# Gelu's result in 32-bit SBUF buffers, and second products three tiles behind the first

### Which function is being tuned?

```python
top_w, top_i = jax.lax.top_k(xf @ Wg + bg, 2)
top_w = jax.nn.softmax(top_w, axis=-1)
w_dense = jnp.sum(jax.nn.one_hot(top_i, E) * top_w[..., None], axis=1)
for e in range(E):
    h = jax.nn.gelu(xf @ W1[e] + b1[e], approximate=False)   # 128 -> 512
    out = out + w_dense[:, e:e + 1] * (h @ W2[e] + b2[e])    # 512 -> 128
```

### What was edited?

Gelu reads the sums from PSUM and writes to one of two 32-bit buffers in SBUF, which lie where the attention's VH was; high and low halves are made from there. There are four buffers of high and of low halves instead of two. Tile j's first products wait for Gelu of tile j-2 (h_ready) instead of its low halves (hl_ready), and Gelu of tile j waits for the low halves of tile j-2. In TensorE's and VectorE's order, the output of a tile comes three tiles behind instead of two.

```diff
--- before.py
+++ after.py
@@ -63,6 +63,8 @@
 PADS = E + E
 IN_BUFS = 8
 Y_BUFS = 24
+H_BUFS = 4
+LAG = 3
 
 
 def build(nc, x, theta_w, phi_w, proj_w, Wk, bk, Wq, bq, Wv, bv, Wg, bg, W1, b1, W2, b2, out):
@@ -86,7 +88,8 @@
         ZN = ZZ[:, :, 2 * P:ROW].bitcast(I32)
         QK = sb("QK", [P, 3, 4, S], F16)
         QH, QL, KH, KL = (QK[:, :, j, :] for j in range(4))
-        VH = sb("VH", [P, 4, T, VW], F16)
+        VHF = sb("VHF", [P, 4 * T * VW], F16)
+        VH = VHF[:].rearrange("p (a t c) -> p a t c", a=4, t=T)
         VL = sb("VL", [P, 4, T, P], F16)
         EH = sb("EH", [P, 2, T, S], F16)
         EL = sb("EL", [P, 2, T, S], F16)
@@ -185,8 +188,10 @@
         Xg = Xw.rearrange("p (g d) -> p g d", g=E * HC)
         tin = EH0[:, 0:IN_BUFS * 2 * ROW].rearrange("p (b q r) -> p b q r", q=2, r=ROW)
         zT = EH0[:, IN_BUFS * 2 * ROW:IN_BUFS * 2 * ROW + 4 * TR].rearrange("p (b h r) -> p b h r", b=2, h=2)
-        hh, hl = (EH1[:, at:at + 2 * HC * TR].rearrange("p (b r) -> p b r", b=2)
-                  for at in (4 * TR, 4 * TR + 2 * HC * TR))
+        hh, hl = (EH1[:, at:at + H_BUFS * HC * TR].rearrange("p (b r) -> p b r", b=H_BUFS)
+                  for at in (0, H_BUFS * HC * TR))
+        VH0 = VHF[:].bitcast(F32)
+        H32 = [VH0[:, b * HC * TR:(b + 1) * HC * TR] for b in range(2)]
         y32 = [t.bitcast(F32)[:, TR * b:TR * (b + 1)].rearrange("p (q c) -> p q c", q=2)
                for t in (EL0, QK0[:, 8 * S:]) for b in range(t.shape[1] // (2 * TR))]
         yid = sb("yid", [P, Y_BUFS, 2], U32)
@@ -1120,7 +1125,7 @@
                 b = j % 2
                 pe.wait_ge(zt_ready, j + 1)
                 if j >= 2:
-                    pe.wait_ge(hl_ready, j - 1)
+                    pe.wait_ge(h_ready, j - 1)
                 for q in (None,) if j < WHOLE else halves(j):
                     e = expert(j, q)
                     r = slice(0, TR) if q is None else slice(q * P, (q + 1) * P)
@@ -1134,7 +1139,7 @@
 
             def output(j):
 
-                b = j % 2
+                b, d = j % 2, j % H_BUFS
                 pe.wait_ge(hl_ready, j + 1)
                 if j >= 2:
                     pe.wait_ge(y_ready, j - 1)
@@ -1147,12 +1152,12 @@
                     for c in range(HC):
                         k = slice(c * TR + q * P, c * TR + (q + 1) * P)
                         if c < HC - 1:
-                            mm(o_, hh[:, b, k], both[c], c == 0, False)
-                            mm(o_[:, 0:P], hl[:, b, k], both[c][:, :, 0, :], False, False)
+                            mm(o_, hh[:, d, k], both[c], c == 0, False)
+                            mm(o_[:, 0:P], hl[:, d, k], both[c][:, :, 0, :], False, False)
                         else:
-                            mm(o_[:, 0:P], hl[:, b, k], both[c][:, :, 0, :], False, False)
+                            mm(o_[:, 0:P], hl[:, d, k], both[c][:, :, 0, :], False, False)
                             mm(o_[:, 0:P], mine, B2[:], False, False)
-                            last = mm(o_, hh[:, b, k], both[c], False, True)
+                            last = mm(o_, hh[:, d, k], both[c], False, True)
                 last.then_inc(y_full, 1)
 
             pe.wait_ge(table_ready, 2)
@@ -1180,17 +1185,18 @@
                 if listed_at(j, 0) // E == WHOLE // E:
                     pe.wait_ge(table_ready, 8)
                 hidden(j)
-                if j == 2:
+                if j == LAG:
                     pe.wait_ge(last_logits_read, 1)
                     pe.wait_ge(wexp_lo, 2 * PAIRS)
                     pe.wait_ge(b2_ready, 1)
                     pe.wait_ge(picks_made, 2)
-                if j == 3:
+                if j == LAG + 1:
                     pe.wait_ge(rank_read, B)
-                output(j - 2)
+                if j >= LAG:
+                    output(j - LAG)
                 if j + 2 < NT:
                     rows_T(j + 2)
-            for j in (NT - 2, NT - 1):
+            for j in range(NT - LAG, NT):
                 output(j)
 
 
@@ -1479,13 +1485,17 @@
                 b = j % 2
                 act.wait_ge(h_full, j + 1)
                 r = slice(0, len(halves(j)) * P)
-                h_, high = (o.rearrange("p (c r) -> p c r", c=HC)[:, :, r] for o in (WIDE[b], hh[:, b, :]))
-                nc.scalar.activation(h_, h_, ACT.Gelu, scale=1 / WS).then_inc(h_ready, 1)
+                sums, h_, high = (o.rearrange("p (c r) -> p c r", c=HC)[:, :, r]
+                                  for o in (WIDE[b], H32[b], hh[:, j % H_BUFS, :]))
+                if j >= 2:
+
+                    act.wait_ge(hl_ready, j - 1)
+                nc.scalar.activation(h_, sums, ACT.Gelu, scale=1 / WS).then_inc(h_ready, 1)
 
                 act.wait_ge(h_ready, j + 1)
-                if j >= 2:
-
-                    act.wait_ge(y_full, j - 1)
+                if j >= H_BUFS:
+
+                    act.wait_ge(y_full, j - H_BUFS + 1)
                 cp(high, h_).then_inc(hh_ready, 1)
 
             for j in range(NT):
@@ -2029,12 +2039,12 @@
             def low_halves(j):
                 b = j % 2
                 dve.wait_ge(hh_ready, j + 1)
-                if j >= 2:
-
-                    dve.wait_ge(y_full, j - 1)
+                if j >= H_BUFS:
+
+                    dve.wait_ge(y_full, j - H_BUFS + 1)
                 r = slice(0, len(halves(j)) * P)
                 h_, high, low_ = (o.rearrange("p (c r) -> p c r", c=HC)[:, :, r]
-                                  for o in (WIDE[b], hh[:, b, :], hl[:, b, :]))
+                                  for o in (H32[b], hh[:, j % H_BUFS, :], hl[:, j % H_BUFS, :]))
                 nc.vector.tensor_tensor(low_, h_, high, ALU.subtract).then_inc(hl_ready, 1)
 
             def output(j):
```

### What did one profiled run look like?

One profiled execution on the slowest core, in us unless ns is written; L12 is line 12 of the kernel. 1 busy time (PEld: TensorE's weight loads), 2 busy tenths in 40 slices (PEclk: granted clock), 3 DMA queues, 4 the chain that ended last, 5 costly groups with the idle time before them and its releaser, 6 DMA issues.

```text
span 462.7 us, 12241 instructions
## 1 busy us (share of the span) xinstructions
PE 381.5 (82%) x3919; PEld 284.9 (62%) x3919; DVE 360.5 (78%) x1024; ACT 331.7 (72%) x650; POOL 299.3 (65%) x304
## 2 busy tenths in 40 slices
PE   4677779997999989999959776566999999999524
PEld 3443356675766666767637544554988999887412
DVE  3795789998799898988796489778898876655556
ACT  4687858785796867877747777358778788866454
POOL 9423735677778786675658848767777777775610
PEclk9996999999999999999998989887999999999955
DMA  6006022300000000002401101133244333331387
GB/s 227 1 13 172 2 46 48 137 4 0 2 2 1 1 2 1 2 2 62 120 2 32 36 29 36 48 103 84 71 124 110 106 99 97 101 89 43 99 243 256
DMA packets 31776, 30.68 MB, mean 66 GB/s; under 512 B 8678, under 2 KB 24953, under 8 KB 31721
## 3 DMA queue, kind: packets, MB, share of 16 engines
q1 hardware_dynamic: 27402, 21.05, 16.5%
q0 software_dynamic: 4320, 8.92, 5.8%
HBM read 17.87 MB, written 12.08 MB: 65 GB/s over the span
## 4 chain that ended last, share of the span: by engine, by line
PE 48%; DVE 24%; issue 9%; ACT 8%; POOL 7%; DMA 3%; SPq 0%; POOLq 0%; ACTq 0%; DVEq 0%
PE SC L742 14%; PE PV L742 13%; PE MX L742 13%; PE PR L742 5%; POOL zbuf L605 4%; DVE mx L1761 4%; DVE EL L1784 3%; DVE EH L2038 2%; ACT QK L1213 1%; ACT EH L1303 1%; PE PR L1100 1%; ACT E L1302 1%; DVE QK L1735 1%; ACT X L1213 1%; DVE topi L1602 1%
## 5 line engine op out<-in xcount | busy, mean ns | idle before, releaser
L1302 ACT ACTIVATE E<-SC 128x512 f32<-128x512 f32 x128 | 77.1, 602 | 43.1 <-PE SC L742 40.2
L742 PE MATMUL SC<-QK 128*128 128x512 f16 x326 | 92.9, 392 | 10.1 <-ACT EH L1303 3.6
L742 PE MATMUL PV<-VH,EH 128*128 128x129 f16 x512 | 96.0, 227 | 6.0 <-DVE TOK L1803 6.0
L742 PE MATMUL PV<-VH,EL 128*128 128x129 f16 x512 | 95.7, 224 | 0.0
L742 PE MATMUL PV<-VL,EH 128*128 128x128 f16 x512 | 95.6, 222 | 0.0
L605 POOL DMA_INDIRECT zbuf<-ZZ,posi x64 | 66.9, 1045 | 26.0 <-issue 17.9
L1761 DVE TENSOR_REDUCE mx<-MX 128x1 f32<-128x1024 f32 x56 | 68.2, 1218 | 19.9 <-PE MX L742 19.7
L1303 ACT ACTIVATE EH<-SC 128x512 f16<-128x512 f32 (+1 forms) x128 | 77.2, 603 | 0.0
L657 POOL TENSOR_TENSOR EL<-E,EH 128x1024 f16<-128x1024 f32 (+1 forms) x28 | 59.6, 2128 | 13.5 <-ACT EH L1303 13.3
L731 POOL DMA_INDIRECT ybuf<-EL,yid x55 | 53.7, 977 | 21.9 <-issue 14.0
L742 PEld LDWEIGHTS PV<-VH,EH 128*128 128x128 f16 (+1 forms) x512 | 50.9, 99 | 12.5 <-issue 5.6
(11 more groups left out here) (254 smaller groups left out, 889.4 us busy)
## 6 DMA issues: line engine op xcount, KB each, us to landing
EH<-zbuf SPq DMA_DIRECT2D x28, 130.0 KB, 2.4
X<-in_x_dram SPq DMA_DIRECT2D x4, 512.0 KB, 5.4
X<-in_L_ffn_W_dram SPq DMA_DIRECT2D x1, 2048.0 KB
EL<-ybuf SPq DMA_DIRECT2D x4, 512.0 KB, 4.1
out_dram<-X SPq DMA_DIRECT2D x8, 256.0 KB, 3.6
W1H<-in_L_ffn_W_dram SPq DMA_DIRECT2D x4, 256.0 KB, 4.6
W1L<-in_L_ffn_W_dram SPq DMA_DIRECT2D x4, 256.0 KB, 6.2
zbuf<-zer SPq DMA_DIRECT2D x16, 64.0 KB, 1.8
```

What stands on the lines that cost most here:

```text
L742: return nc.tensor.matmul(o, w, r, start=start, stop=stop)
L1302: nc.scalar.activation(E32h[h][:, p, :], SC[:, p, :], ACT.Exp, scale=sc)
```

### How fast was the old version?

| | |
|---|---|
| median of 3 runs | 464.9 us (464.54 to 467.36) |
| the profiled execution, its time / its span | 464.5 us / 462.7 us |
| TensorE matmuls (PE), busy | 381.5 us, 82% |
| VectorE (DVE) / ScalarE (ACT) / GpSimd (POOL), busy | 360.5 / 331.7 / 299.3 us |
| mean granted TensorE clock | 0.94 |
| low halves, L2038, 128x1024 f16 from 32-bit PSUM | 1224 ns each |
| L1784, same shape and operation, 32-bit operand in SBUF | 1362 ns each |
| high halves, L1489 (helper line L1213), 128x1024 | 1024 ns each |
| Gelu, L1483, 128x1024 | 1010 ns each |

### What was predicted before the run?

TensorE was taken to bound the kernel where the change acts. Savings of 1.1 (loop waits) + 0.4 (tile 2) + 0.1 (end) = 1.6 us gave 464.9 - 1.6 = 463.3 us, range 461.5 to 465.8.

### Did it help?

The kernel now needs 2.0% more time.

| | before | after |
|---|---|---|
| median, 10 runs each | 464.92 us (464.41 to 470.42) | 475.12 us (472.07 to 478.02) |
| ratio, 95% interval | | 1.0199 [1.0156, 1.0242] |
| the profiled execution, its time / its span | 464.5 / 462.7 us | 477.38 / 475.6 us |
| GpSimd (POOL) busy | 299.3 us | 314.2 us |
| low halves, 128x1024, each | 1224 ns (L2038) | 1227 ns (L2048) |

The kernel became 2% slower. TensorE is not the reason. The busy time by stretch (columns as in the earlier trace rows) shows it as full as before; the line of 365 to 375 us holds the start of a tile that waited for its input.

The account below looks back on a forecast made before the run.

Parts of the forecast that it names:

- a price on VectorE alone: VectorE's subtraction, each tile: reading SBUF instead of PSUM, 1362 ns against 1224 ns, 0.14 us more, fits into idle time.
- the scatters to begin no later than before: GpSimd's scatters at the kernel's end: already back to back, begin no later than before, gain about 0.1 us.
- The wait for the low halves: TensorE's first products: waits of 0.7 and 0.4 us in the loop go, and 0.3 to 0.6 us at tile 2.
- the strongest way to a slower kernel: Table stretches and end: later sums delay input loads and scatters one tile, some 3 us beyond the saving, about 466.5 us.

### Why was the prediction wrong?

**The main cause.** The kernel took 475.12 instead of 464.92 us, ratio 1.0199 [1.0156, 1.0242], because VectorE's subtraction (high half from Gelu's 32-bit result) now has both of its operands in SBUF. A scatter that GpSimd begins while it runs ends only about 0.85 us behind it: most took 1.39 us instead of 0.97. With that one operand exchanged in the kernel before, and nothing else, the kernel took 2.04% more [1.08, 2.99]; with a one-operand instruction in its place in the changed kernel it took 0.44% less than before [0.02, 0.87].

The Trainium skill says as much, in "SBUF — State Buffer", section "Who interferes with whom": a VectorE instruction with two SBUF inputs contends with a GpSimd instruction that reads SBUF, and one with at most one SBUF input, outside the two-port modes, does not. The traces agree on the first (scatters of 1.39 us) and on the second (0.97 us). A scatter here takes its row numbers from SBUF; that this very read is what is held was not tried apart.

**The step that failed.** The prediction granted the move to SBUF a price on VectorE alone, 0.14 us more for each subtraction, to be paid out of VectorE's idle time. For GpSimd it had no price, and it expected the scatters to begin no later than before. The subtraction's price on VectorE was nothing (1227 against 1224 ns). The price fell on GpSimd: its last 94 scatters took 12.8 us beyond 0.97 us each, against 0.5 us before.

The kernel before had shown that the price on VectorE was none, and where the real one lies. The 0.14 us came from the mean, 1362 ns, of 28 subtractions with both operands in SBUF (L1784). Their median is 1218 ns (smallest, median and largest in the first line below). Four took 1.70 to 2.65 us, and these four alone ran beside a TENSOR_TENSOR of GpSimd, as at 101.92 us; their excess, 4.0 us over 28, is the whole 0.14 us. And the scatter at 437.68 us, in the chain that ended last, took 1.43 us and ended 0.85 us behind an addition of VectorE with both operands in SBUF:

```profile
L1784 DVE TENSOR_TENSOR EL<-E,EH x28: 1207/1218/2650, 65.8 to 280.1; 128x1024 f16<-128x1024 f32 x28
...
101.13 2.36 POOL L687 TENSOR_TENSOR X<-X,W1H 128x1024 f32<-128x1024 f32 x1
101.92 2.65 DVE L1784 TENSOR_TENSOR EL<-E,EH 128x1024 f16<-128x1024 f32 x1
...
437.57 0.69 DVE L2068 TENSOR_TENSOR TOK<-TOK,EL 128x512 f32<-128x512 f32 x1 [0.32 <-ACT EL L1213]
437.68 1.43 POOL L731 DMA_INDIRECT ybuf<-EL,yid  x1 [0.30 <-issue]
```

**Why GpSimd could not bear it.** In the kernel before it is busy 7.56 or 7.74 of 10 us through the loop, which looks like a quarter to spare. But each scatter of 0.97 us is followed by 0.30 us of issue, in which it waits for nothing that the profile shows: 1.27 us apiece, and it runs so without a pause from 304 to 420 us, working off a backlog, because it has to scatter the last batch's tokens before it turns to the results. Its true reserve was 5.3 us of waiting for sums at the end. Taking 12.8 - 0.5 = 12.3 us more and eating up 5.2 us of waiting makes 7.1 us; from the first scatter of the last batch to the last of all the profiles show 143.7 - 136.5 = 7.2 us. The two profiled executions are 12.9 us apart: 7.2 of that, 1.4 more from the last scatter's issue to its landing (5.60 against 4.23 us), 0.3 behind it, and 4.0 from ahead of the loop. The last two are put down to the spread of the runs, and the landing is not the hold's work: with Gelu in PSUM, or with one SBUF operand, it took 5.88 and 6.00 us and the kernel lost nothing. So of the 10.2 us between the medians these profiles show 7.2 as the hold's; where the rest lies, one profile of each kernel does not settle.

**Why it repeats each tile.** Two scatters take 2 x 1.27 = 2.54 us, TensorE's tile 2.96 us. With one scatter held for 0.42 us, two take 2.96 us, from 379.43 to 382.40 us for example: GpSimd falls into step with the subtraction, begins one of two scatters inside it each time, and never gains on its backlog.

**What was right.** The wait for the low halves went away and TensorE did gain: from tile 1's first products to the last matmul 117.1 us before (317.82 to 434.94) and 114.5 us after (321.80 to 436.27), 2.6 us where the prediction had counted 1.5 for these waits. The waits for the low halves were 1.7 us of it, in the loop and at tile 2; a wait of 1.1 us at the loop's end went too, two new ones took 1.2 us back, and the rest is busy time (112.8 against 111.7 us). With the hold removed by the one-operand instruction, the kernel took 0.44% less than before [0.02, 0.87], 2.0 us where 1.6 were forecast; the interval barely excludes no gain, and the medians lie 1.4 us apart. In the changed kernel it is worth nothing, since GpSimd ends the chain.

**The way to a loss that was named.** As the strongest way to a slower kernel the prediction named the lag: sums and input loads one tile later, 466.5 us. The input loads did hold TensorE, for 0.9 us in all; but with the lag and the four buffers and Gelu left in PSUM the ratio was 1.0007 [0.9966, 1.0048], and with a lag of two and Gelu in SBUF the kernel was as slow as the changed one, 1.0195 [1.009, 1.0301]. The lag neither caused nor cured the loss.

### What carries over to other kernels?

When an operand moves from PSUM to SBUF, count how many SBUF operands each VectorE instruction has afterwards, and look at what GpSimd does during it: the price may stand in another engine's rows while the moved instruction keeps its time. Read GpSimd's reserve from what ends its idle time, not from its busy share: here the "issue" between scatters was no reserve, only the waits for other engines were. Before a price is taken from a mean, look at the median, and at what ran beside the instructions that took long. An instruction that does as much with a single SBUF operand, here a sum over an axis of length one, tells such a hold from everything else that a move to SBUF changes.

### What did the runs show of the hardware?

Beyond what the cause needed: between subtraction and scatter the hold is one-sided here. In the changed kernel the subtractions keep 1.23 us while they hold scatters (378.75, 381.71 us); the two within whose first 0.02 us a scatter began took 1.28 and 1.27 us (333.13, 415.06 us), and those two scatters were not held. A scatter that began just ahead of a subtraction, at 378.16 us, kept its 0.97 us though the subtraction ran beside its last 0.38 us. A held scatter ended 0.85 us behind the subtraction although a free one takes 0.97 us, so about 0.12 us of it, by this difference, passed before it was held. With GpSimd's own TENSOR_TENSOR the subtraction was the one to wait: in the kernel before, four of 28 (L1784) took 1.70 to 2.65 us beside one, the other 24 about 1.22 us. A 128x1024 pass of VectorE with 32-bit input took the same from PSUM (1224 ns) as from SBUF (1227 ns with two SBUF operands, 1219 ns as a sum with one).
